# The first of three additions of returned rows moved from VectorE to GpSimd, between a turn's scatters

**Profiler page.** One profiled execution on the slowest core, in us unless ns is written; L12 is line 12 of the kernel. 1 busy time (PEld: TensorE's weight loads), 2 busy tenths in 40 slices (PEclk: granted clock), 3 DMA queues, 4 the chain that ended last, 5 costly groups with the idle time before them and its releaser, 6 DMA issues. The chain is left out here.

```text
span 1938.6 us, 35191 instructions
## 1 busy us (share of the span) xinstructions
PE 1484.3 (77%) x11884; PEld 1174.9 (61%) x11885; DVE 1090.7 (56%) x2619; ACT 776.8 (40%) x1394; POOL 1004.0 (52%) x938
## 2 busy tenths in 40 slices
PE   6868885899879998898898985137777877777773
PEld 4557783566556776676666753126666767666662
DVE  6545553677755586777767875413232455455445
ACT  3323332556544564555645543113333333333331
POOL 4664545888631125455554566434454555555553
PEclk9989987999998999999999988658888888899886
DMA  9955343699630001111111117463444676676645
GB/s 300 280 189 157 118 145 115 190 289 302 201 109 1 2 9 67 48 56 56 50 61 47 54 64 266 144 193 118 124 133 136 200 222 218 209 218 206 187 144 177
DMA packets 193523, 281.23 MB, mean 145 GB/s; under 512 B 28515, under 2 KB 160240, under 8 KB 190582
## 3 DMA queue, kind: packets, MB, share of 16 engines
q1 hardware_dynamic: 145446, 155.12, 28.1%
q0 software_dynamic: 34560, 84.30, 12.3%
q10 hardware_dynamic: 13392, 40.11, 6.3%
HBM read 137.66 MB, written 152.25 MB: 150 GB/s over the span
## 5 line engine op out<-in xcount | busy, mean ns | idle before, releaser
L2365 POOL DMA_INDIRECT y_rows<-se_ys,se_yidx x320 | 324.9, 1015 | 315.3 <-issue 281.4
L1532 POOL DMA_INDIRECT x_slots<-wide,a_sidx x256 | 257.6, 1006 | 95.1 <-issue 70.7
L2394 PE MATMUL ps<-wide,se_hT 128*128 x640 | 188.4, 447 | 107.4 <-ACT se_hT L2445 90.8
L1519 POOL TENSOR_TENSOR flat<-flat,a_rs 128x512 f32<-128x512 f32 x64 | 70.1, 1096 | 286.2 <-DVE a_rs L2009 284.3
L2394 PEld LDWEIGHTS ps<-wide,se_hT 128*128 128x128 f32 x640 | 137.1, 225 | 132.3 <-issue 112.0
L2425 PE MATMUL ps<-w_up,se_xsT 128*128 x1280 | 171.5, 291 | 5.0 <-issue 4.3
L2425 PEld LDWEIGHTS ps<-w_up,se_xsT 128*128 128x128 f32 x1280 | 161.6, 205 | 12.3 <-issue 11.8
L2511 DVE SCALAR_TENSOR_TENSOR se_h<-ps,se_h 128x512 f32<-128x512 f32 x80 | 55.3, 692 | 201.6 <-ACT se_h L2449 180.7
L1642 PE MATMUL ps<-w_up 128*128 128x256 f32 x448 | 119.7, 418 | 31.6 <-issue 31.2
L2406 PE MATMUL ps<-ident,se_xs 128*128 128x128 f32 x640 | 91.6, 291 | 60.3 <-DMA se_xs<-x_slots 59.3
L2442 ACT COPY se_xsT<-ps 128x512 f32<-128x512 f32 x80 | 47.0, 588 | 223.7 <-PE ps L2406 112.1
(11 more groups left out here) (369 smaller groups left out, 3555.9 us busy)
## 6 DMA issues: line engine op xcount, KB each, us to landing
x_slots<-wide SPq DMA_DIRECT2D x50, 1032.0 KB, 13.8
se_xs<-x_slots SPq DMA_DIRECT2D x80, 516.0 KB
se_got<-y_rows ACTq DMA_DIRECT2D x56, 512.0 KB
wide<-x_slots SPq DMA_DIRECT2D x20, 516.0 KB
e_xr<-in_x SPq DMA_DIRECT2D x16, 512.0 KB
w_up<-in_up SPq DMA_DIRECT2D x8, 1024.0 KB
wide<-in_down SPq DMA_DIRECT2D x5, 1024.0 KB
y_rows<-se_ys,se_yidx POOLq DMA_INDIRECT x320
```

The source lines that it names most:

```text
L1519: pool.tensor_tensor(pn[:, m % 2].rearrange("p j h k -> p h j k"), sc[:, m % 2, :, :, 0:S], rs[:, m % 2].rearrange("p (h j) -> p h j", h=2 ...
L1532: pool.indirect_dma_start(out=x_slots, out_offset=bass.IndirectOffsetOnAxis(ap=sidx[:, r % 2, t, k_:k_ + 1], axis=0), in_=stage[:, t, k_, ...
L2365: pool.indirect_dma_start(out=y_rows, out_offset=bass.IndirectOffsetOnAxis(ap=yidx[:, (w - 2) % TR, b:b + 1], axis=0), in_=ys[:, (w - 2) % ...
L2394: last = pe.matmul(y_bank(w, side)[:, (b % 2) * D:(b % 2 + 1) * D], hT[:, b, :], w_dn[:, bass.ds(e[b], 1), :].rearrange("p o n -> p (o n)" ...
```

**Starting point.**

- time, median of 3 runs: 1630.26 us (1629.59 to 1636.32)
- span of the profiled execution (its time without the profiler was not kept): 1938.6 us
- PE busy in the span: 1484.3 us (77%)
- DVE (VectorE) busy: 1090.7 us (56%)
- POOL (GpSimd) busy: 1004.0 us (52%)
- ACT (ScalarE) busy: 776.8 us (40%)

**Reference program.**

```python
combine = jnp.zeros((T, E), xf.dtype).at[jnp.arange(T)[:, None], tidx].add(tw.astype(xf.dtype))

def body(acc, ew):
    wu, wd, c = ew
    return (acc + c[:, None] * (relu2(xf @ wu) @ wd), None)
routed, _ = jax.lax.scan(body, jnp.zeros_like(xf), (up_w, down_w, combine.T))
shared = relu2(xf @ shared_up_w) @ shared_down_w
return (routed + shared).reshape(B, S, Hd)
```

**Patch.** GpSimd, between the two scatters of the blocks that ScalarE scaled and the two of those that VectorE scaled, waits for the loaded half tile and does the first addition (of two results each, 128 x 512 numbers). In turns without scatters it does the addition alone. VectorE now waits for `joined` before its second addition.

```diff
@@ -2367,6 +2367,18 @@
                                         out_offset=bass.IndirectOffsetOnAxis(ap=yidx[:, (w - 2) % TR, b:b + 1], axis=0),
                                         in_=ys[:, (w - 2) % TR, b, :], in_offset=None,
                                         bounds_check=T * K2 - 1, oob_is_err=False).then_inc(y_out[(w - 2) % TR], 16)
+                                if side == 0:
+                                    join(w, q, u)
+                        else:
+                            join(w, q, u)
+
+                    def join(w, q, u):
+                        if u is not None and not (isinstance(u, int) and u == 0):
+                            half_ = (w - 1) % 2
+                            pool.wait_ge(here[half_], (q * 2 + (w - 1) // 2 - HOLD // 2 + 1) * 16)
+                            pool.nop(nofuse=True)
+                            pool.tensor_tensor(got[:, half_, 0:2], got[:, half_, 0:2], got[:, half_, 2:4], ALU.add
+                                               ).then_inc(joined, 1)
                     pipeline(pool, turn)
                     for landed in y_out:
                         pool.wait_ge(landed, NG // TR * GB * 16)
@@ -2524,10 +2536,7 @@
 
                             tile = q * 2 + (w - 1) // 2 - HOLD // 2
                             half_, v = (w - 1) % 2, u - 1
-                            dve.wait_ge(here[half_], (tile + 1) * 16)
                             wait(dve, added, v)
-                            dve.tensor_tensor(got[:, half_, 0:2], got[:, half_, 0:2], got[:, half_, 2:4], ALU.add
-                                              ).then_inc(joined, 1)
                             dve.wait_ge(joined, v + 1)
                             dve.nop(nofuse=True)
                             dve.tensor_tensor(got[:, half_, 0], got[:, half_, 0], got[:, half_, 1], ALU.add
```

**Effect.** Run time went up by 4.0%.

The changed kernel takes 1695.4 us (median of 4 runs, 1687.6 to 1700.8) against 1630.8 us of the kernel before on the same chip: a ratio of 1.040, 95% interval 1.035 to 1.044, slower by 65 us. The profiled span after is 1699.0 us.

A forecast was written before the change was run, and what follows sets the result against it. The prediction took GpSimd's turn, four scatters plus the moved addition, to grow to 6.5 us, with VectorE's wait partly absorbed. A loss of 0.9 us in each of 53 turns, about 48 us over 1630.26, gave 1678 us, range 1638 to 1710.

The forecast's parts named there:

- the turn is set by GpSimd's four scatters and the moved addition: Last stage: GpSimd needs 5.1 + 1.4 = 6.5 us a turn, so a quick turn grows from 5.0 us by 1.5.
- the scatters follow each other every 1.29 us without a pause: Last stage, quick turn: GpSimd issues scatters every 1.29 us, four taking 5.1 us, as long as TensorE's turn.
- the addition takes 1.10 us on GpSimd: Moved addition in the last stage: 1.10 us, as for the same shape in another stage, plus 0.30 us between instructions.
- each of 53 turns loses 0.9 us: Last stage: 0.9 us lost in each of the 53 summing turns that also scatter, about 48 us.
- the last turns, which scatter nothing, lose nothing: End of the last stage: nothing lost in the last three turns.
- VectorE's wait behind two scatters delays TensorE: Summing turns: VectorE's second addition starts 3.4 us later, ahead of the transposed-row copy and product h, which TensorE needs.
- VectorE is idle 2.4 us a turn before the product h: Last stage: VectorE's mean idle time there, 108.7 us over 46, absorbs part of the delay.
- the 0.68 us saved on VectorE could bring the time down to 1600 to 1625 us where there is slack: Other side, 53 turns: slack hides the delay; 1600 us at best, more likely 1625; faster by over 0.5% had chance 0.06.

**Why the prediction was right.**

The kernel got slower by 65 us (1630.8 to 1695.4) because GpSimd, which already needed nearly the whole turn for its four scatters, was given 1.43 us more to do in each of the 53 turns that both scatter and sum. Adding unrelated work of the same size to GpSimd (1.3 us busy a turn, for which no other engine waits), and nothing else, made the kernel slower by 3.7% (3.1 to 4.3%), against 4.0% (3.5 to 4.4%) for the change. The forecast was 1678 us, slower, with GpSimd's longer turn as the main term. The direction and that mechanism were right; the size came close partly by judgement, as the terms below show.

- That the turn is set by GpSimd's four scatters and the moved addition: confirmed. The estimate was 6.5 us (5.1 + 1.4); measured were 6.6 us, with GpSimd idle for little more than the 0.3 us between its instructions.
- That the scatters follow each other every 1.29 us without a pause, 5.1 us for four: this left out what the rows of the first profile already showed, one scatter of 1.47 us, begun while VectorE was adding, with a pause of 2.99 us before it. In a second profile of the unchanged kernel the mean scatter is 1.02 us, so four take 5.3 us.
- That the addition takes 1.10 us on GpSimd, as it did in an earlier stage: too small. It took 1.29 us here. The sum still held by luck, since the gaps around it were smaller: it follows the scatter at once, and 0.17 us later comes the next, which takes 0.25 us longer because VectorE's second addition runs at that moment. Addition, gaps and the longer scatter together cost 1.43 us, against 1.4 in the sum. (Before the change the four scatters of a turn already lost 0.2 us to VectorE's additions, so what GpSimd needs in a turn grew from 5.3 us to 6.6, by 1.3 us.)
- That each of 53 turns loses 0.9 us: this is the term that was mis-sized. The turn before could not be read well from a profile whose span was 308 us too long; it gave 5.0 us for a quick turn and 6.4 us scaled down, so a loss of anything from 0.1 to 1.5 us, and 0.9 was chosen between them and not worked out. The second profile, with a span of 1637.3 us, shows 5.6 us. The loss is 1.0 us a turn, 53 us against the 48 forecast.
- That the last turns, which scatter nothing, lose nothing: they and the ends behind them lost 2.6 us. There the addition takes 1.26 to 1.29 us on GpSimd instead of 0.68 us on VectorE, and VectorE waits for it.
- The rest of the 65 us, some 9 us, is not placed with certainty. 5.8 us of the difference between the two profiles arose before the first changed instruction ran.
- That VectorE's wait behind two scatters delays TensorE: it does, in part of the turns. VectorE was idle for 3.6 us in one turn, close to the 3.4 us forecast, and TensorE then 1.45 us; from 1320 to 1560 us TensorE waited so in 17 of 36 turns, 29.3 us in all. It waited for the copy of transposed rows and not for the product h; the prediction had named both. With the wait alone, and VectorE doing all additions, the kernel took 1.018 of the time before, so the wait has a cost of its own. The change's loss does not need it: the unrelated work on GpSimd cost nearly as much with no such wait. With the addition put at the start of GpSimd's turn, ahead of the scatters, the kernel took 1.034 of the time before; that does not decide it, since VectorE still waited nearly as long (107.7 us against 116.1).
- That VectorE is idle 2.4 us a turn before the product h and so absorbs a part of the delay: that was the long profile. In the second one it is 31.2 us over 42 turns, 0.7 us a turn.
- That the 0.68 us saved on VectorE could bring the time down to 1600 to 1625 us where there is slack: this did not happen, but the saving is real. With the addition left out altogether the kernel took 1614.5 us, 23 us less than before, so 1600 us was hardly in reach even if the addition cost nothing anywhere. The change took a burden off an engine that did hold the turn, and put it on one that had 0.4 us of room for 1.43 us of work.

The Trainium skill, "GPSIMD Engine Reference", section "Elementwise — side-by-side cycle accounting", gives an addition of 2048 numbers as 1.96 times slower there than on VectorE. The traces agree for 512 in this stage: 1294 ns against 680 ns, 1.90 times. In the attention stage, with 1057 ns, it is 1.55 times.

**What to carry to other kernels.**

Before moving work to an engine, work out what that engine needs in a turn, with the gaps that always stand between its instructions, and compare it with the turn: GpSimd was busy 72% of the time and had 0.4 us of 5.65 us left, most of it in a few long gaps and not in each turn. Taking work from an engine that holds the turn helps only up to the next limit, here 0.5 us away. And where a profile's span is far above the timed runs, take durations of instructions from it, but neither the length of a turn nor the slack in it.

**What was not expected of the hardware.**

A scatter that starts just behind one of VectorE's additions takes longer. In the timeline of the kernel before, profiled again:

```profile
1434.30 0.98 POOL L2365 DMA_INDIRECT y_rows<-se_ys,se_yidx  x1 [0.30 <-issue]
1435.47 0.68 DVE L2529 TENSOR_TENSOR se_got<-se_got 128x512 f32<-128x512 f32 x1
1435.59 1.42 POOL L2365 DMA_INDIRECT y_rows<-se_ys,se_yidx  x1 [0.30 <-issue]
```

0.98 us became 1.42 us; with VectorE's addition started 0.22 us ahead it was 1.33 us, and a scatter that had started 0.09 us ahead of the addition kept its 0.98 us. Over 1320 to 1560 us of that trace, every scatter that began while VectorE was not adding took 0.98 us (122 of them); of the 47 that began during an addition 25 took longer, up to 1.51 us. Without the first addition the mean scatter was 996 ns, with it 1023 ns.

GpSimd's own addition does not have this effect. In the changed kernel all 35 scatters right behind it took 1.21 to 1.23 us, but VectorE's second addition was running at the start of each. Where GpSimd did additions that nobody waits for, the 56 scatters right behind one that began while VectorE was not adding took 0.99 to 1.00 us.

The Trainium skill, "GPSIMD Engine Reference", section "Specifications", says that GpSimd shares its ports to SBUF with VectorE and collides with VectorE's instructions of two SBUF inputs; VectorE's additions here have two, and the traces agree with it, by up to 0.53 us a scatter. That it is the ports was not tested apart.

The same addition of 128 x 512 numbers took GpSimd 1057 ns (median) in the attention stage and 1294 ns between scatters, while VectorE was idle in the turn shown. It was 1261 ns at the least in the last two turns too, where no scatter stands beside it. Why was not tried.
